# Adjacency loads of a graph attention kernel: from 32 whole rows per load to a quarter of all 128 rows per load

## What was changed

The view `adj_v` now gives partition p row p of the tile, and unit `u` columns 2048u to 2048u + 2047 of all 128 rows. A load still brings 1 MB, in 128 runs of 8192 bytes that lie 32 KB apart in HBM. A row's eight pieces then lie in one partition, so the weights are the identity times a power of two for each piece. `pack_w` is made from `ident`; `pack_blk`, `pack_i` and the clearing of `pack_w` are gone, four constants of GpSimd and one of VectorE with them. The products keep their number, shapes and types.

```diff
-        adj_v = adj.rearrange("(T u s n) (m e) -> T u (n m) s e", u=UNITS, s=UT, n=ROWS_STEP, m=BITS)
+        adj_v = adj.rearrange("(T p) (u e) -> T u p e", p=P, u=UNITS)
...
-        POOL_CONSTS = 22
+        POOL_CONSTS = 18
...
-                    sp.dma_start(adj_raw[:, n % HELD], adj_v[t, u]).then_inc(s_adj_in[n % HELD], 16)
+                    sp.dma_start(adj_raw[:, n % HELD].rearrange("p s e -> p (s e)"), adj_v[t, u]).then_inc(s_adj_in[n % HELD], 16)
...
-            const(pool.memset(pack_blk[:], 1.0))
-            const(pool.iota(pack_i[:], [[0, 1]], base=0, channel_multiplier=1))
...
-            const(pool.affine_select(pack_blk[:], pack_blk[:], [[-BITS, ROWS_STEP]], ALU.is_ge, 0.0, base=0,
-                                     channel_multiplier=1))
...
-            const(pool.affine_select(pack_blk[:], pack_blk[:], [[BITS, ROWS_STEP]], ALU.is_ge, 0.0, base=BITS - 1,
-                                     channel_multiplier=-1))
...
-            const(v.memset(pack_w[:], 0.0))
             const(v.memset(seg_top[:], 0.0))
-            dve.wait_ge(s_pool_const, 14)
-            dve.wait_ge(s_dve_const, 7)
+            dve.wait_ge(s_pool_const, 11)
+            dve.wait_ge(s_dve_const, 6)
             v.tensor_tensor(bit_mask[:], bit_one[:], bit_ramp[:], ALU.logical_shift_left)
-            n = step(v.tensor_single_scalar(pack_i[:], pack_i[:], BITS - 1, ALU.bitwise_and))
-            after(n)
-            n = step(v.tensor_single_scalar(pack_i[:], pack_i[:], 127 + 9 + WORDS.bit_length() - 1, ALU.add))
-            after(n)
-            n = step(v.tensor_single_scalar(pack_i[:], pack_i[:], 23, ALU.logical_shift_left))
-            after(n)
             for s in range(BITS):
-                last = v.tensor_scalar(pack_w[:, s, s * ROWS_STEP:(s + 1) * ROWS_STEP], pack_blk[:],
-                                       pack_i[:].bitcast(F32)[:, 0:1], None, ALU.mult)
+                last = v.tensor_single_scalar(pack_w[:, s, :], ident[:], float(2 ** (s + 9 + WORDS.bit_length() - 1)),
+                                              ALU.mult)
             const(last)
```

More of the change, by code:

```diff
@@ L51, in gat_kernel @@
     WORDS = N // BITS
-    ROWS_STEP = P // BITS
     UT = BITS // UNITS
@@ L121, in gat_kernel @@
         pack_w = sb("pack_w", [P, BITS, P], BF16)
-        pack_i = sb("pack_i", [P, 1], I32)
-        pack_blk = sb("pack_blk", [P, ROWS_STEP])
         ones_row = sb("ones_row", [2, P], BF16)
@@ L385, in _ @@
             pe.wait_ge(s_pool_const, POOL_CONSTS)
-            pe.wait_ge(s_dve_const, 10)
+            pe.wait_ge(s_dve_const, 9)
             pack_places(0)
@@ L518, in staged @@
                                      ACT.Copy).then_inc(s_staged, 1)
-            act.wait_ge(s_dve_const, 10)
+            act.wait_ge(s_dve_const, 9)
             deviation(0)
@@ L729, in _ @@
             const(v.tensor_copy(missed[:, 3:4], ones_f[:]))
-            assert const.n == 10
+            assert const.n == 9
             def pick_words(t, at):
```

## What the kernel has to compute

```python
h = jnp.maximum(_layernorm(x), 0.0)
support = (h @ weight).reshape(-1, H, D).transpose(1, 0, 2)
f1 = jnp.einsum('hnd,hd->hn', support, weight_u[..., 0])[:, None, :]
f2 = jnp.einsum('hnd,hd->hn', support, weight_v[..., 0])[:, :, None]
masked = leaky_relu(f1 + f2, 0.2) * adj
...
attn = softmax of masked over its nonzero elements
out = einsum('hnm,hmd->hnd', attn, support) + bias + h @ proj_w.T + proj_b
return x + out
```

## Where the time went without the edit

| | |
|---|---|
| median of 3 runs | 918.21 us (915.63 to 918.34) |
| profiled execution, its own time | 915.82 us |
| span of the profiled execution | 914.1 us |
| mean granted TensorE clock | 0.867 |
| TensorE busy | 730.2 us (80%) |
| VectorE busy | 650.9 us (71%) |
| GpSimd busy | 531.6 us (58%) |
| ScalarE busy | 128.6 us (14%) |
| read from HBM, written | 328.99 MB, 16.91 MB |

### Its profile

One profiled execution on the slowest core, in us unless ns is written; L12 is line 12 of the kernel. 1 busy time (PEld: TensorE's weight loads), 2 busy tenths in 40 slices (PEclk: granted clock), 3 DMA queues, 4 the chain that ended last, 5 costly groups with the idle time before them and its releaser, 6 DMA issues.

```text
span 914.1 us, 11345 instructions
## 1 busy us (share of the span) xinstructions
PE 730.2 (80%) x3015; PEld 441.9 (48%) x3015; DVE 650.9 (71%) x2785; ACT 128.6 (14%) x478; POOL 531.6 (58%) x602
## 2 busy tenths in 40 slices
PE   2979999999567878787877888787877888777854
PEld 0656666666324435454543545344443545445533
DVE  4557566666258886786879678696978779697774
ACT  0223332223110100000110000010100001110010
POOL 4434555455377765766566676666666666676350
PEclk9989999999869878788898879797887889788776
DMA  9999999999999999999999999999999999999220
GB/s 299 406 396 389 401 406 409 406 404 409 367 366 392 396 398 390 365 384 387 373 388 385 398 365 390 394 362 397 329 399 382 379 385 389 397 369 397 102 61 21
DMA packets 115393, 329.84 MB, mean 361 GB/s; under 512 B 13472, under 2 KB 40274, under 8 KB 115328
## 3 DMA queue, kind: packets, MB, share of 16 engines
q1 hardware_dynamic: 79232, 277.89, 78.6%
q0 software_dynamic: 18432, 34.30, 10.9%
q10 hardware_dynamic: 17664, 16.91, 5.3%
HBM read 328.99 MB, written 16.91 MB: 378 GB/s over the span
## 4 chain that ended last, share of the span: by engine, by line
DMA 33%; PE 31%; DVE 28%; issue 3%; POOL 3%; ACT 2%; POOLq 0%; SPq 0%; DVEq 0%; ACTq 0%
DMA adj_raw<-in_adj 23%; PE ps_agg L441 8%; PE ps_words L380 8%; DMA att<-in_x 8%; DVE att L881 6%; PE ps_two L380 5%; PE ps_two L361 3%; PE ps_agg L361 3%; DVE cand L737 3%; DVE out_tile L893 3%; PE ps_score L425 2%; DMA att<-support_table,idx 1%; DVE stats L771 1%; DMA support_table<-att 1%; DVE onehotT L825 1%
## 5 line engine op out<-in xcount | busy, mean ns | idle before, releaser
L666 POOL DMA_INDIRECT att<-support_table,idx x384 | 417.4, 1087 | 238.7 <-issue 104.1
L380 PE MATMUL ps_words<-adj_raw,pack_w 128*128 128x512 fp8e4 x640 | 190.7, 436 | 35.7 <-DMA adj_raw<-in_adj 35.7
L441 PE MATMUL ps_agg<-att,ident 128*128 128x260 f32 x640 | 182.6, 440 | 15.2 <-DVE att L881 15.2
L441 PEld LDWEIGHTS ps_agg<-att,ident 128*128 128x128 f32 x640 | 139.3, 224 | 50.6 <-issue 26.1
L380 PE MATMUL ps_two<-adj_raw,pack_w 128*128 128x512 fp8e4 x384 | 122.2, 467 | 30.1 <-DMA adj_raw<-in_adj 30.1
L380 PEld LDWEIGHTS ps_words<-adj_raw,pack_w 128*128 128x128 bf16 x640 | 63.2, 108 | 138.7 <-DMA adj_raw<-in_adj 50.8
L881 DVE TENSOR_TENSOR att<-att 128x1536 f32<-128x1536 f32 x64 | 109.5, 1750 | 0.6 <-ACT att L575 0.6
L737 DVE MAX8 cand<-ps_words 128x8 f32<-128x128 f32 x320 | 67.1, 281 | 38.5 <-PE ps_words L380 38.5
L380 PEld LDWEIGHTS ps_two<-adj_raw,pack_w 128*128 128x128 bf16 x384 | 39.5, 115 | 99.0 <-DMA adj_raw<-in_adj 44.7
L657 POOL COPY record<-att 128x8 f32<-128x8 f32 x64 | 13.7, 214 | 120.3 <-ACT att L517 120.3
L815 DVE TENSOR_SCALAR edge_slot<-edge_rec,edge_at 128x2 f32<-128x2 f32 (+1 forms) x34 | 8.3, 244 | 85.9 <-ACT edge_rec L569 85.9
(11 more groups left out here) (126 smaller groups left out, 832.5 us busy)
## 6 DMA issues: line engine op xcount, KB each, us to landing
adj_raw<-in_adj SPq DMA_DIRECT2D x256, 1024.0 KB, 15.2
support_table<-att ACTq DMA_DIRECT2D x16, 520.0 KB, 10.8
att<-in_x SPq DMA_DIRECT2D x16, 512.0 KB, 7.9
out<-out_tile ACTq DMA_DIRECT2D x64, 128.0 KB, 6.5
att<-support_table,idx POOLq DMA_INDIRECT x384
w_all<-in_proj_wT SPq DMA_DIRECT2D x2, 128.0 KB, 5.9
w_all<-in_weight SPq DMA_DIRECT2D x2, 128.0 KB, 6.3
uv_row<-in_weight_u SPq DMA_DIRECT2D x1, 128.0 KB, 3.8
```

What stands on the lines that cost most here:

```text
L380: mm = nc.tensor.matmul(ps_words[buffer_of(t)][:, k * 512:(k + 1) * 512], pack_w[:, u * UT + s, :], adj_low[:, n % HELD, s, k * 512:(k + 1 ...
L441: mm = nc.tensor.matmul(ps_agg[:, b, 0:ROW], ident[:] if k < OWN else onehotT[:, g % RING, b], gathered[:, g % RING, b, k], start=(k == 0) ...
L666: pool.indirect_dma_start(gathered[:, g % RING, b, k, :], None, table, bass.IndirectOffsetOnAxis(idx[:, g % RING, b, k:k + 1], 0), bounds_ ...
```

## Forecast, written ahead of the run

The prediction took DMA as nearly always busy, but only 207 us of 260:850 as loads on the chain, the rest TensorE and VectorE work. 915.8 - 6.1 (4.8 + 1.3) gave 910 us; range 894 to 931, the forecast's own 901 to 913.

## Measured

Change in run time: -1.1%.

The changed kernel takes **908.26 us**, the median of 4 runs (903.56 to 911.19), beside 917.50 us of the kernel before on the same chip (4 runs, 915.63 to 918.34): a ratio of 0.989, 95% interval 0.9866 to 0.9915. So the gain is 10 to 12 us. The profiled execution of the changed kernel took 911.19 us, the slowest of its four; its span is 909.5 us.

The account below looks back on a forecast made before the run.

Parts of the forecast that it names:

- the line: DMA packet price fitted through two measured packet sizes: 38.2 ns for 1000 bytes plus 7.3 ns for each packet.
- the fetches: Instruction fetches on another queue, in packets of the new size: mean 317 ns, 11 less than two small packets.
- the 18.4 us of the sum: Adjacency loads: DMA time saved over all 256 loads, at 9 ns a packet pair, 2.8% of each load.
- 4.8 + 1.3 us: Saving that counts on the chain of waits: 4.8 us in 260:850, 1.3 us in the x loads of 120:235.
- the slack of 15.8 us: First stage: time from a table store's issue until its buffer is written again; a landing after 15.7 us just holds.
- the signs of being wrong: As many packets as before, a rate under 410 GB/s, growing waits for loads, or ScalarE waiting for a store.
- the rival of the other queues: Table stores, taking turns with larger load packets, land later and delay each of 14 groups by one us: 924 us; chance 0.08.
- Start and products: Start costs nothing, with TensorE still starting at 16.0 us; products keep number, shape and type: zero.
- All of the DMA time: Rival for both stages: all 18.4 us of saved load time counts, 897 us; chance 0.15.
- the clock: Shorter TensorE waits may spare stretches at the low clock: some us below 897, with no row to settle it.
- Nothing changes: Rival for the loads: packets stay 4096 bytes, or spread rows cost what packets save: 913 to 917 us; chance 0.20.
- a slower fetch: Rival: reading pieces 32 KB apart in HBM slows adjacency loads 7%: 931 us on the chain, 963 on all loads; chance 0.15.

Follow-up runs that it names:

- run2k: The changed kernel with runs of 2048 bytes, four to a row in each load, and products reordered to match: 946.53 us, ratio 1.030 to the kernel before.
- run4k: The changed kernel's layout and weights, but each load takes two 4096-byte runs per row, 16 KB apart: 922.53 us, ratio 1.0034 to the kernel before.
- again: The changed kernel run once more, unaltered, on another chip: 906.75 us, ratio 0.9868 to the kernel before.
- half: The changed kernel loading only half of the adjacency, in 4096-byte runs, with zero weights for the rest and as many products: 870.45 us, ratio 0.9494.
- hold: The changed kernel with SP waiting for all table stores before it issues the loads of adjacency tile 18: 900.29 us, ratio 0.9815 to the kernel before.
- before_hold: The kernel before, with SP waiting for all table stores before it issues the loads of adjacency tile 18: 913.39 us, ratio 0.9933.
- before_split: The kernel before, with the last group's table store issued tile by tile: 913.87 us, ratio 0.9959.
- split: The changed kernel with the last group's table store issued tile by tile: 907.07 us, ratio 0.9867 to the kernel before.

## Review

### Why the prediction was right, and where its sum was off

**The time** of 910 us is 1.7 us from the median, inside the forecast's own range of 901 to 913. That it came so near is in part luck. The gain was put at 6.1 us, and is 10 to 12: the saved time that counts was put too low, and the late store at the boundary, at nothing. And the sum started from 915.8 us where the kernel before has a median of 917.5 beside this result.

**Packets: right in rate, near in price.** 46,464 packets came, as forecast, and 421 GB/s. The busy time that a packet costs was 12.0 ns, 13.0 in run2k, where 9 were taken between 7.3 from the line and 11 from the fetches; the fetches of 317 ns were the nearer row. In elapsed time the 18.4 us of the sum are 17.1.

**What counts of it: the step that failed.** The sum let 4.8 + 1.3 us count, a third, since "On the chain lie only 207 us of loads". Measured is 10 to 12 of 17.1, 60 to 70%; about as much in run2k; and 15.8 of 18.7, over 80%, between run4k and `again`, which have the same layout.

- Before 120 us: nothing was counted, for the sum took the chain in 120:235 and 260:850 alone. Here 2.6 (`again`) to 3.7 us were gained, up to 0.6 of them by the first store, which is issued at 34.8 where it was 35.4. In the first groups the queue is late: `half` issues its third store at 59.7, the changed kernel at 64.6, the kernel before at 68.3.
- 120:235: 1.3 us were counted, 2.4 gained. The kernel before was 2.8 us behind the work's step of 12.66, so there was hardly more to gain. The chain has x loads for half of the time, and that share doesn't tell how far the loads lag behind the work.
- First stage as a whole: the last store is issued 6.1 us earlier, in `again` 5.0, and between `hold` and `before_hold` it is 4.4. The saved time of the 17 tiles read there is 17/64 of 17.1 us, 4.5. So by its size all of it arrives. The full queue isn't what tells this: the share of 120:235 is 1.04 before and 1.03 in the changed kernel, which goes at the step that `half` has with 0.75.
- Second stage: 4.8 us were counted. What is left of the 10 to 12 us after the 1 to 2 us that arrive at the first gather is 8 to 10 us, of 12.6 saved. The traces bear this out: from the landing of the last store to the end of the span it is 668.2, 672.1 and 674.7 us in the kernel before, `before_split` and `before_hold`, and 665.7, 661.7, 659.9 and 662.0 in the changed kernel, `again`, `split` and `hold` (one execution each): 10 us between the medians. Part of the DMA time did stay behind the work, as forecast: the share fell from 1.01 to 0.97. That work and gathers set most of the remainder is shown by `half`; which of them, it doesn't tell.

**The boundary: missed.** The DMA share isn't 1.00 to 1.04 through both stages, as the prediction read it: in the kernel before it is 0.91 in 235:260. The sum gave nothing for the last table store, though the rival had its landing worked out: 15.7 us, and the median measured is 15.3. I asked only whether ScalarE's copy would wait for a buffer, and took the slack of 15.8 us to hold. It didn't quite: the copy waited for a store in five places, 11.9 us in all, which the prediction had named among the signs of being wrong. These waits cost nothing there, for the groups kept their step of 12.66 us. The store that everything waits for is the last one, whose slack is zero: it took 4.0 us more, and gave back most of the first stage's gain. By that the rival of the other queues was right in mechanism and wrong in place. The rule that engines take queues in turn by packets (the Trainium skill, DMA: Bandwidth & Descriptors, Queues, rings and completion order) agrees with the trace: 102 packets of either queue in 108:110 beside 8192-byte packets. The last store, which has no x load beside it, lands after 8.3 us beside 2 KB packets (run2k), 10.3 beside 4 KB, 14.3 beside 8 KB and 16.6 beside 16 KB.

**Start and products: right.** TensorE starts 0.3 us earlier, and run4k, with all of the new weights and none of the new packets, isn't faster than before.

**The other rivals.** All of the DMA time (897 us) was too much, as the falling DMA share shows; as a share, 60 to 70% lies about midway between all and the chain's third. That the clock adds to it is not shown: run4k ran at a granted clock of 0.890, higher than the 0.867 of the kernel before, and was no faster. Nothing changes, and a slower fetch, fell with run4k and the 421 GB/s.

### What to carry to other kernels

Make runs of a DMA long: each packet cost about 12 to 13 ns beside its bytes when 2 KB became 4 and 4 became 8, and rows 32 KB apart in HBM loaded at the rate of rows without a gap, 409 against 410 GB/s.

To price a faster load, the chain's share of loads was too low a figure here, a third where 60 to 70% counted, and a DMA share at its ceiling says nothing by itself: it was 1.03 where the step was the work's own. What tells is the step of a stage beside that of a run that loads half as much. Where the two are equal, a faster load gains nothing more; where the step is longer, it can gain the difference. And sum over every stretch in which loads run, the first one too.

Ask at every boundary between stages which transfer comes last, and what is queued beside it. Loads for later that share the engines with a store which everyone waits for can be held back by one wait, and this was worth about half as much as the change itself.

### What the runs showed of the hardware that was not expected

The price of a packet in busy time of one DMA engine: 13.0 ns between 2 and 4 KB, 12.0 ns between 4 and 8 KB, 7.5 between 8 and 16 KB.

A queue of 1 KB packets slows down with the size of the packets beside it, not only with their bytes: the same last store of 520 KB took 8.3, 10.3 and 14.3 us beside 387, 410 and 421 GB/s of loads in packets of 2, 4 and 8 KB, and 4.75 us with the loads held back. With 16 KB it took 16.6 us, but most of it ran beside few packets of the loads (305 beside 30 in 2 us).
